# Attention in a fused RNN, attention and expert kernel: the global keys' weights of four query blocks turned by one group of narrow products

**Trace summary.** The page is one execution under the profiler, slowest core; times in us unless marked ns, Lnnn a source line. Parts: engine busy times, 40 slices in busy tenths (PEclk is TensorE's granted clock), DMA queues, the critical chain, the costliest instruction groups (busy, mean ns, idle before and its releaser), DMA issues. The chain is left out here.

```text
span 2993.6 us, 152497 instructions
## 1 busy us (share of the span) xinstructions
PE 2756.2 (92%) x64287; PEld 2502.8 (84%) x64287; DVE 1765.9 (59%) x10034; ACT 2021.5 (68%) x6682; POOL 780.5 (26%) x1353
## 2 busy tenths in 40 slices
PE   0699999999999999999999999995999999888675
PEld 0599999999999999999999999994888888788332
DVE  6555555555555555555555555555777777788115
ACT  4477777777777777777777777773887888455000
POOL 0122222222222222222222222221222221232241
PEclk9999999999999999999999999997999999999677
DMA  6000000000000000000000000001111110111677
GB/s 252 3 4 5 5 5 5 5 4 5 4 5 5 5 5 5 5 5 5 5 5 5 5 5 4 5 5 44 36 37 36 36 37 15 39 43 43 225 269 303
DMA packets 62732, 114.98 MB, mean 38 GB/s; under 512 B 25152, under 2 KB 28800, under 8 KB 61920
## 3 DMA queue, kind: packets, MB, share of 16 engines
q1 hardware_dynamic: 51120, 89.20, 8.5%
q0 software_dynamic: 6400, 9.45, 0.9%
q10 hardware_dynamic: 4528, 6.60, 0.6%
HBM read 78.46 MB, written 25.30 MB: 35 GB/s over the span
## 5 line engine op out<-in xcount | busy, mean ns | idle before, releaser
L575 DVE CUSTOM_DVE_ANT_1 h_parts<-ps_ta,h_parts 128x64 f16<-128x64 f32 x1024 | 230.1, 225 | 660.6 <-ACT ps_ta L495 659.9
L493 ACT ACTIVATE h_parts<-ps_ha,z_undo 128x64 f16<-128x64 f32 x1024 | 318.2, 311 | 318.5 <-PE ps_ha L415 282.0
L415 PE MATMUL ps_ha<-h_parts,w_hi 128*128 128x32 f16 x8192 | 519.5, 177 | 0.1
L415 PE MATMUL ps_ha<-h_parts,w_lo 128*128 128x32 f16 x8192 | 514.9, 176 | 0.0
L415 PE MATMUL ps_hb<-h_parts,w_lo 128*128 128x32 f16 x8192 | 514.8, 176 | 0.0
L415 PE MATMUL ps_hb<-h_parts,w_hi 128*128 128x32 f16 x8192 | 514.5, 176 | 0.0
L415 PEld LDWEIGHTS ps_ha<-h_parts,w_hi 128*128 128x128 f16 x8192 | 395.3, 96 | 62.4 <-issue 52.3
L415 PE MATMUL ps_ha<-h_parts,w_hi_s 128*128 128x32 f16 x8192 | 368.8, 176 | 0.5 <-DVE none L575 0.5
L415 PE MATMUL ps_hb<-h_parts,w_hi_s 128*128 128x32 f16 x8192 | 359.6, 176 | 0.0
L415 PEld LDWEIGHTS ps_hb<-h_parts,w_hi 128*128 128x128 f16 x8192 | 349.9, 96 | 0.0
L415 PEld LDWEIGHTS ps_ha<-h_parts,w_lo 128*128 128x128 f16 x8192 | 349.7, 96 | 0.0
(11 more groups left out here) (278 smaller groups left out, 7878.6 us busy)
## 6 DMA issues: line engine op xcount, KB each, us to landing
w<-in_w SPq DMA_DIRECT2D x32, 1024.0 KB, 8.0
x_sb<-in_x SPq DMA_DIRECT2D x8, 2048.0 KB, 22.9
r_b<-s_ln SPq DMA_DIRECT2D x32, 512.0 KB, 3.6
out_y<-x_sb SPq DMA_DIRECT2D x32, 512.0 KB, 14.3
s_wn<-wn POOLq DMA_DIRECT2D x16, 512.0 KB, 3.0
sm<-rows SPq DMA_DIRECT2D x384, 1.0 KB, 2.0
wn_c<-s_wn ACTq DMA_DIRECT2D x11, 512.0 KB, 9.2
wn_c<-s_wn SPq DMA_DIRECT2D x5, 512.0 KB, 8.5
```

Of the source, the lines that this page charges most:

```text
L415: ins = nc.tensor.matmul(ps_h[half][i][:, p, m % 2, s // 2, :], w[:, k, m * 128:(m + 1) * 128], hx[q][:, k, r, :], start=False, stop=last, ...
L493: nc.scalar.activation(h_hi[p][:, 2 * half:2 * half + 2, s, :], z, ACT.Tanh, scale=z_undo[:, 0:1]).then_inc(hi_ready[half], 1)
L575: nc.vector.tensor_tensor_reduce(h_lo[p][:, 2 * half:2 * half + 2, s, :], h[half][:], h_hi[p][:, 2 * half:2 * half + 2, s, :], H_SCALE, -3 ...
```

**Timings so far.**

| what | value |
|---|---|
| median of three runs | 2991.74 us (2991.05 to 3003.78) |
| profiled execution, its own time | 2995.86 us |
| its span | 2993.6 us |
| busy in the span: TensorE, VectorE, ScalarE, GpSimd | 92%, 59%, 68%, 26% |
| 2200 to 2300 us, busy us: TensorE, VectorE, ScalarE, GpSimd | 100.00, 79.83, 79.61, 21.18 |
| 2300 to 2400 us, busy us: TensorE, VectorE, ScalarE, GpSimd | 100.00, 78.79, 80.52, 18.19 |
| granted TensorE clock in both stretches | 1.00 |

**Task.**

```python
B, S, D = x.shape                       # 32, 1024, 128 after the first layer
i, j = jnp.arange(S)[:, None], jnp.arange(S)[None, :]
local = (j <= i) & (j >= i - 128)
mask = (local | (j % 64 == 0) | (j < 4)) & spike_bool[None, :]
Q = x @ Wq + bq; K = x @ Wk + bk; V = x @ Wv + bv
scores = jnp.where(mask, jnp.einsum('bid,bjd->bij', Q, K) / sqrt(D), -inf)
w = nan_to_num(softmax(scores))
out = jnp.einsum('bij,bjd->bid', w, V) @ Wo + bo
```

**Change tried.** The global keys' weights of a block are no longer transposed block by block. The weights of four blocks now lie side by side in one pr tile. With every fourth block four narrow products against the identity (32 weight columns each) turn the global columns of all four blocks, each onto its own 32 partitions of one 128 x 128 tile. ScalarE copies this third part of the PSUM tile for every fourth block only. The value product with the global keys then also runs for four blocks at a time, as four products with the same 128 x 128 moving tile and four copies of the global values: copy k holds them on the rows of band k, and zeros elsewhere. To fill the copies, the projection makes four narrow products in place of one, and VectorE four additions in place of one. The product's 32 weight columns hold the 19 global keys and 13 of the columns beside them, whose turned weights meet zero rows of the copies.

```diff
     OWN = Q + NG
     V = C + 1
     LAG_E, LAG_N, LAG_T, LAG_V = 1, 2, 4, 5
-    NPR = 6
+    PACK = 4
+    STEP = Q // PACK
     with ExitStack() as ctx:
         st = Store(nc, ctx)
         bo = st.sb("bo", [C, 1])
@@ -926,8 +927,8 @@
         lk = [st.sb(f"lk{p}", [C, NQ, OWN]) for p in range(2)]
         qt = [st.sb(f"qt{p}", [C, L]) for p in range(2)]
         vt = [st.sb(f"vt{p}", [Q, NQ, V]) for p in range(2)]
-        vg = [st.sb(f"vg{p}", [Q, C]) for p in range(2)]
-        pr = [st.sb(f"pr{i}", [Q, NK]) for i in range(NPR)]
+        vg = [st.sb(f"vg{p}", [Q, PACK, C]) for p in range(2)]
+        pr = [st.sb(f"pr{i}", [Q, PACK, NK]) for i in range(2)]
         pt = [st.sb(f"pt{i}", [Q, 3, Q]) for i in range(2)]
         mx, nr, nm, den, rden, rv = (st.sb(n, [Q, 2 * NQ]) for n in ("mx", "nr", "nm", "den", "rden", "rv"))
         ps_p = [st.ps(f"ps_p{i}", [128, 512]) for i in range(2)]
@@ -953,6 +954,8 @@
         rv_ready = st.sem("rv_ready")
         p_ready = st.sem("p_ready")
         t_done = st.sem("t_done")
+        packed = st.sem("globals_turned")
+        globals_half = st.sem("globals_half")
         pt_ready = st.sem("pt_ready")
         pv_done = st.sem("pv_done")
         o_added = st.sem("o_added")
@@ -960,6 +963,10 @@
         def back(b, p, i, lag):
 
             return (b, p, i - lag) if i >= lag else (b - 1, 1 - p, i - lag + NQ)
+
+        def weights_of(n):
+
+            return pr[n // PACK % 2][:, n % PACK, :]
 
         def xb(b):
             return x_sb[:, b, :]
@@ -995,8 +1002,9 @@
                         last = nc.tensor.matmul(bank[:, n * V:(n + 1) * V], lk[p][:, j, NG:], wvx[:],
                                                 start=(n == 0), stop=True, skip_group_check=True)
                     if piece == 4:
-                        last = nc.tensor.matmul(bank[0:NG, 2 * V:2 * V + C], lk[p][:, 0, 0:NG], wvx[:, 0:C],
-                                                start=False, stop=True, skip_group_check=True)
+                        for at in range(0, Q, STEP):
+                            last = nc.tensor.matmul(bank[at:at + STEP, 2 * V:2 * V + C], lk[p][:, 0, 0:STEP], wvx[:, 0:C],
+                                                    start=False, stop=True, skip_group_check=True)
                 last.then_inc(proj_done, 1)
 
             def pe_scores(pe, b, p, i):
@@ -1014,12 +1022,16 @@
                 pe.wait_ge(p_ready, n + 1)
                 if n >= 2:
                     pe.wait_ge(pt_ready, n - 1)
-                w = pr[n % NPR]
+                w = weights_of(n)
                 out = ps_t[i % 2]
                 if i:
                     nc.tensor.transpose(out[:, 0, :], w[:, 0:Q], ident[:])
-                nc.tensor.transpose(out[:, 1, :], w[:, OWN:NK], ident[:])
-                nc.tensor.transpose(out[:, 2, :], w[:, Q:2 * Q], ident[:]).then_inc(t_done, 1)
+                if i % PACK == PACK - 1:
+                    for j in range(PACK):
+                        last = nc.tensor.matmul(out[j * STEP:(j + 1) * STEP, 2, :], pr[n // PACK % 2][:, j, Q:Q + STEP],
+                                                ident[:], start=True, stop=True, skip_group_check=True)
+                    last.then_inc(packed, 1)
+                nc.tensor.transpose(out[:, 1, :], w[:, OWN:NK], ident[:]).then_inc(t_done, 1)
 
             def pe_values(pe, b, p, i):
                 n = b * NQ + i
@@ -1033,10 +1045,13 @@
                 if i:
                     nc.tensor.matmul(out, vt[p][:, i - 1, 0:C], w[:, 0, :], start=(i % 4 == 0), stop=False,
                                      skip_group_check=True)
-                nc.tensor.matmul(out, vt[p][:, i, 0:C], w[:, 1, :], start=(i == 0), stop=False,
-                                 skip_group_check=True)
-                nc.tensor.matmul(out, vg[p][:], w[:, 2, :], start=False, stop=True, skip_group_check=True
-                                 ).then_inc(pv_done, 1)
+                last = nc.tensor.matmul(out, vt[p][:, i, 0:C], w[:, 1, :], start=(i == 0), stop=False,
+                                        skip_group_check=True)
+                if i % PACK == PACK - 1:
+                    for j in range(PACK):
+                        last = nc.tensor.matmul(ps_o[i // PACK][:, j * Q:(j + 1) * Q], vg[p][:, j, :], w[:, 2, :],
+                                                start=False, stop=True, skip_group_check=True)
+                last.then_inc(pv_done, 1)
 
             @block.tensor
             def _(pe):
@@ -1069,22 +1084,24 @@
                 n = b * NQ + i
                 lo, c = (0 if i else Q), NQ * p + i
                 act.wait_ge(nm_ready, n + 1)
-                nc.scalar.activation(pr[n % NPR][:, lo:NK], pr[n % NPR][:, lo:NK], ACT.Exp, bias=nm[:, c:c + 1],
+                w = weights_of(n)[:, lo:NK]
+                nc.scalar.activation(w, w, ACT.Exp, bias=nm[:, c:c + 1],
                                      scale=SCALE, accum_out=den[:, c:c + 1]).then_inc(exp_done, 1)
 
             def act_norm(act, b, p, i):
                 n = b * NQ + i
                 lo, c = (0 if i else Q), NQ * p + i
                 act.wait_ge(rv_ready, n + 1)
-                nc.scalar.mul(pr[n % NPR][:, lo:NK], pr[n % NPR][:, lo:NK], rv[:, c:c + 1]).then_inc(p_ready, 1)
+                w = weights_of(n)[:, lo:NK]
+                nc.scalar.mul(w, w, rv[:, c:c + 1]).then_inc(p_ready, 1)
 
             def act_pt(act, b, p, i):
                 n = b * NQ + i
                 act.wait_ge(t_done, n + 1)
                 if n >= 2:
                     act.wait_ge(pv_done, n - 1)
-                lo = 0 if i else 1
-                nc.scalar.copy(pt[i % 2][:, lo:3, :], ps_t[i % 2][:, lo:3, :]).then_inc(pt_ready, 1)
+                lo, hi = (0 if i else 1), (3 if i % PACK == PACK - 1 else 2)
+                nc.scalar.copy(pt[i % 2][:, lo:hi, :], ps_t[i % 2][:, lo:hi, :]).then_inc(pt_ready, 1)
 
             @block.scalar
             def _(act):
@@ -1120,8 +1137,10 @@
                 nc.vector.tensor_tensor(vt[p][:, j:j + n, :], bank[:, 0:n * V].rearrange("q (i c) -> q i c", c=V),
                                         bvx[:].unsqueeze(1).to_broadcast([Q, n, V]), ALU.add).then_inc(v_evac, 1)
                 if piece == 4:
-                    nc.vector.tensor_tensor(vg[p][0:NG, :], bank[0:NG, 2 * V:2 * V + C], bvx[0:NG, 0:C], ALU.add
-                                            ).then_inc(v_evac, 1)
+                    for k in range(PACK):
+                        rows = slice(k * STEP, k * STEP + NG)
+                        ins = nc.vector.tensor_tensor(vg[p][rows, k, :], bank[rows, 2 * V:2 * V + C], bvx[rows, 0:C], ALU.add)
+                    ins.then_inc(v_evac, 1)
 
             def dve_mask(dve, b, p, i):
 
@@ -1129,12 +1148,13 @@
                 lo, c = (0 if i else Q), NQ * p + i
                 row = vt[p][:, i, C:V]
                 dve.wait_ge(s_done, n + 1)
-                if n >= NPR:
-                    dve.wait_ge(t_done, n - NPR + 1)
+                if n >= 2 * PACK:
+                    dve.wait_ge(packed, n // PACK - 1)
+                    dve.wait_ge(t_done, n // PACK * PACK - PACK)
                 if i == 0:
                     dve.wait_ge(v_evac, 4 * b + 4)
                 apart(dve, waits_apart)
-                nc.vector.tensor_tensor_reduce(pr[n % NPR][:, lo:NK], ps_s[i % 2][:, lo:NK], mask[:, i, lo:NK], 1.0,
+                nc.vector.tensor_tensor_reduce(weights_of(n)[:, lo:NK], ps_s[i % 2][:, lo:NK], mask[:, i, lo:NK], 1.0,
                                                -3.0e38, ALU.add, ALU.max, mx[:, c:c + 1]).then_inc(masked, 1)
                 dve.wait_ge(masked, n + 1)
                 nc.vector.tensor_scalar(nr[:, c:c + 1], mx[:, c:c + 1], row, -SCALE, ALU.add, ALU.mult
```

**Effect.** The edit cost 0.68% of the run time.

| what | before | after |
|---|---|---|
| median of six executions (range) | 2992.47 us (2991.05 to 3007.64) | 3014.36 us (3008.72 to 3023.58) |
| ratio to before, 95% interval | | 1.0068 [1.0041, 1.0094] |
| span of the profiled execution | 2993.6 us | 3006.9 us |
| first scores to last value product (the attention stage) | 483.1 us | 497.5 us |
| one image, mean of images 2 to 29 | 15.19 us | 15.56 us |

The change makes the kernel slower by 0.7%. Thirteen later executions of the kernel before had a median of 2997.75 us, 5 us above the one in the table, so the difference of the two medians, 22 us, is less sure than its digits look. The page after shows little of the cause in its busy time by engine.

The account below looks back on a forecast made before the run. The prediction took TensorE to bound the attention stage. To the time before, 2992.47 us, it added 3 us of TensorE work and 5 us of scores held up by VectorE, giving 3000 us, range 2979 to 3030.

Parts of the forecast that it names:

- both terms of the sum: Attention stage: TensorE's added work, 0 to 8 us, 3 taken, and scores held up by VectorE, 0 to 15 us, 5 taken.
- Products on different column bands overlap, so a group of four costs what one costs: Value products and projection on TensorE: four narrow products take little more than one; the projection costs 0 to 0.1 us more.
- About 0.1 us is lost at each change of width, so the turn wins nothing over the transposes it replaces: Global columns on TensorE, per image: two groups of four narrow products cost 0.84 to 1.0 us against 0.86 removed.
- TensorE's own work grows by 0 to 8 us, 3 taken: Attention stage: transposes removed against narrow products added, 0 to 0.25 us per image, counted 32 times.
- VectorE's additions may hold up the scores, 0 to 15 us, 5 taken: Attention stage: three more additions of 0.27 us, 0.8 us per image, while TensorE's slots without global work get shorter.
- ScalarE's shorter copies bring nothing: Copies to pt in attention: they get shorter, but ScalarE has slack, so no gain.
- The way to a faster kernel, changes of width that overlap at full clock, 11 us won: Global turn on TensorE: a group of four costs 0.25 us, giving 2980 us; chance of faster by over 0.5% 0.18.
- within 0.5%: Whole kernel: the time stays within 0.5% of before, chance 0.45; slower by over 0.5% had 0.37.

**Why the prediction held in its range and was too low in its middle.**

The prediction put TensorE as the limit of the attention stage and gave 3000 us, 8 us more than before, in a range of 2979 to 3030. Measured were 3014.36 us, 22 us more by the medians (ratio 1.0068 [1.0041, 1.0094], that is 12 to 28 us). The traces put 14.4 us of it into attention. The rest of the 22 is not attributed, and its cause stays open: no term of the prediction covers it, and what lies behind attention took between 434 and 449 us in seven profiles, with the kernel before at 437.2 and the changed one at 435.5. The range was 51 us wide, so that the time fell in it says little by itself; that both terms of the sum were real is what the runs show.

The main cause of the slower kernel is a wait of TensorE for VectorE, and not the narrow products. The four additions that fill the copies of the global values take 1.21 us where one took 0.20. They stand ahead of the mask of block 0, and the scores of block 2 overwrite the PSUM bank that the mask reads, so they may not start before it has ended. Before the change it ended 1.17 us ahead of them, after it 0.06 us ahead, which is no slack. With three of the four additions left out, the wait was gone, and from the first scores to the last value product passed 489.3 us in place of 497.5: 8.2 of the 14.4 us. With full-width transposes in place of the narrow turn as well, 4.2 us more were gone (485.1 us), and 2.0 us were left to the 483.1 of before. With nothing left out and the additions moved behind that mask, 6.1 of the 14.4 us came back (491.4 us), and an image took 15.36 us in place of 15.56.

Point by point:

- *Products on different column bands overlap, so a group of four costs what one costs.* Right, and at the granted clock of 1.00 too, where the rows of the expert stage that it was read from stood at 0.50: four products of the projection took 0.356 us where one had taken 0.324. The Trainium skill, page "TensorE: Matmul & The Clock Gate", section "Part 3: Packing small matmuls — row/col tiling", says that matmuls on different tiles of the array run at once, each further tile costing about 4 ns. The trace agrees on the overlap, with 0.032 us for three more products of two records each, and has 7 ns from one record of a group to the next in place of 4.
- *About 0.1 us is lost at each change of width, so the turn wins nothing over the transposes it replaces.* Right in sign, and close in size. Forecast were 0.84 to 1.0 us for the two groups against 0.86; the traces show 1.01 against 0.87, 0.14 us more per image. Replacing the narrow products by full-width transposes, with the wait out of the way, took 4.2 us off the stage (489.3 to 485.1). The Trainium skill, page "TensorEngine Tiling (Array Packing)", section "Key Properties", says that a change of the tiling mode drains TensorE. The trace is in line with that: 0.20 us pass from the transpose ahead to the first narrow record, and 0.17 us behind the first transpose after them, where 0.11 is the usual pace.
- *TensorE's own work grows by 0 to 8 us, 3 taken.* The term was 0.17 us per image (0.14 the turn, 0.03 the projection), 5.4 us over 32 images: inside its bounds, and 2.4 us low. (An image takes 15.19 us and not the 15.4 read off a count of 13 in 200 us; nothing hangs on it.)
- *VectorE's additions may hold up the scores, 0 to 15 us, 5 taken.* The mechanism was right and named, and this is the term that was mis-sized most: 8.2 us. About 5.8 of them are the wait of the images 2 to 30, 0.9 lie in image 0 and 1.4 behind the start of image 31. Two things were missed. The additions were costed at 0.27 us each, 0.8 more in all; they took 1.0 us more, with starts 0.30 us apart. And the slack, which the trace before held ready (mask of block 0 ended at 2313.82, scores of block 2 at 2315.00), was not read: 1.17 us less 1.0, less the 0.23 us by which the stretch from the scores of slot 5 to those of slot 2 shortened on TensorE (8.52 to 8.29 us without the wait), leaves nothing. With one addition in the changed kernel the slack measured 1.00 us. Once the slack is gone, each late mask costs twice: 0.1 us ahead of the scores, and 0.1 us more until the next transpose.
- *The first and the last image.* They were left out of the sum. With one addition and full-width transposes the middle of the stage costs 0.03 us per image, about 1 us, yet the stage stayed 2.0 us above the 483.1 of before. From the last scores to the last value product it took 8.1 us, and 6.6 before. Of these 1.5 us, 0.7 are the last burst of value products with the global keys, eight records in place of two, and 0.3 the last turn, four transposes in place of one; the other 0.5 are not attributed. Image 0, and image 31 up to its last scores, took 0.4 us less together.
- *ScalarE's shorter copies bring nothing.* Right as far as shown: its busy time fell from 80 to 73 of 100 us, and in the kernel with one addition and full-width transposes, which keeps the shorter copies, an image still took 15.22 us against 15.19 before.
- *The way to a faster kernel, changes of width that overlap at full clock, 11 us won.* Refuted: a group of four costs about 0.5 us with its two changes of width, not 0.25.

The chances leaned to "within 0.5%" (0.45 against 0.37 for slower). The ratio lies at 0.68%, above 0.5%, so the likeliest class was missed, though the interval reaches down to 0.41%. The wait alone does not explain this: the 14.4 us of attention are 0.48%, and only the part that is not attributed takes the ratio over 0.5%.

**What to carry to other kernels.**

Narrow products on different column bands do run at once, four in 0.356 us where one took 0.324. But four of them with a change of width on either side, about 0.5 us, did not beat four single-record transposes, 0.44 us. They should pay where they replace several narrow products of two records each; that was not run here. When a change moves work onto an engine "with slack", read the slack at the one instruction that the limiting engine waits for, here the time from the mask's end to the scores that reuse its bank, and not the busy share: VectorE was idle 17% of the time and still too late, since almost half of its idle time, 1.2 of 2.6 us per image, lay ahead of the mask of block 5 and not of block 0. Where such work must stay, put it behind the instruction that the limiting engine waits for.

**What the runs showed of the hardware that was not expected.**

- Additions of 19 x 128 from PSUM, back to back on VectorE, started 0.20 us apart when all used the first rows, and 0.30 us apart when they ran over the four bands (median duration 269 and 286 ns). The tiles that they write differ too, and why the pace differs is left open.
- The records of four narrow products start in two volleys, one record of each product per volley. In a turn at 2317.97 us the four of a volley start 7 ns apart, and the volleys 0.13 us apart, from first record to first record: the first records of all four products run together, then the second ones.
- A wait of TensorE costs twice. In slot 2 the scores started about 0.1 us late, and the transpose behind them another 0.1 us. With full-width transposes for the turn and all four additions the first delay grew to 0.17 us and the second stayed at 0.10, so the second does not grow with the wait. No run shows what it is made of. The same 0.57 us stand behind scores that follow a change of width (2317.20 to 2317.77).
